# Experts stage of a two-layer kernel: inverse roots ahead of GpSimd's constants, the shared expert's products on VectorE between the router's tables, its sums kept and added in the slot loop

**Trace summary.** How to read it: one execution, slowest core, us unless ns; L and a number is a source line. 1 busy time by engine, 2 the same in 40 slices (tenths; PEclk the granted TensorE clock), 3 DMA queues, 4 the chain that set the end, 5 groups by cost and what they waited for, 6 DMA issues and landing times. The chain is left out here.

```text
span 1524.4 us, 28562 instructions
## 1 busy us (share of the span) xinstructions
PE 1450.3 (95%) x10037; PEld 1275.5 (84%) x10037; DVE 1002.2 (66%) x2354; ACT 845.0 (55%) x1983; POOL 568.9 (37%) x587
## 2 busy tenths in 40 slices
PE   5999997999999999999999999999998988999977
PEld 4899986898998998998999999999996866777755
DVE  4577864787687786786787777776775693222226
ACT  5788874665565565565565565565554222454335
POOL 2122320332232332332333233233234436777753
PEclk8999998999999999999999999999999799999999
DMA  3010100000000000000000000000001823333336
GB/s 115 7 37 2 43 9 22 8 15 8 8 15 8 8 15 8 8 15 8 8 17 5 8 22 1 8 22 1 5 1 59 207 49 111 102 104 104 101 123 237
DMA packets 47817, 63.02 MB, mean 41 GB/s; under 512 B 13232, under 2 KB 34560, under 8 KB 47552
## 3 DMA queue, kind: packets, MB, share of 16 engines
q1 hardware_dynamic: 40096, 40.49, 8.6%
q0 software_dynamic: 7584, 20.72, 4.4%
HBM read 44.54 MB, written 16.65 MB: 40 GB/s over the span
## 5 line engine op out<-in xcount | busy, mean ns | idle before, releaser
L1146 POOL TENSOR_TENSOR a_prob<-a_prob,a_inv 128x256 f32<-128x256 f32 (+6 forms) x224 | 282.9, 1269 | 563.0 <-DVE a_inv L1120 562.7
L1038 ACT ACTIVATE a_pthi<-psum 128x512 fp32r<-128x512 f32 (+3 forms) x384 | 180.1, 491 | 204.0 <-PE psum L1002 203.8
L1084 DVE TENSOR_TENSOR a_ptlo<-psum,a_pthi 128x512 fp32r<-128x512 f32 (+3 forms) x384 | 203.9, 549 | 51.9 <-ACT a_pthi L1038 50.9
L1065 ACT ACTIVATE a_prob<-psum,a_nmx 128x256 f32<-128x256 f32 (+6 forms) x224 | 178.1, 796 | 54.3 <-DVE a_nmx L1115 32.7
L1115 DVE TENSOR_REDUCE a_nmx<-psum 128x1 f32<-128x1024 f32 (+7 forms) x256 | 191.0, 752 | 9.0 <-ACT a_prob L1065 0.5
L1002 PE MATMUL psum<-ident,a_prob 128*128 128x128 f32 x1120 | 153.7, 274 | 3.0 <-ACT a_prob L1065 2.4
L1002 PEld LDWEIGHTS psum<-ident,a_prob 128*128 128x128 f32 x1120 | 129.5, 141 | 11.2 <-ACT a_prob L1065 3.0
L42 PE MATMUL psum<-a_qkhi 128*128 128x512 f32 (+4 forms) x384 | 137.6, 358 | 0.0
L44 PE MATMUL psum<-a_pthi,a_vlo 128*128 128x512 f32 (+3 forms) x384 | 132.6, 345 | 0.0
L43 PE MATMUL psum<-a_ptlo,a_vhi 128*128 128x512 f32 (+3 forms) x384 | 132.5, 345 | 0.0
L42 PE MATMUL psum<-a_pthi,a_vhi 128*128 128x512 f32 (+3 forms) x384 | 132.4, 345 | 0.0
(11 more groups left out here) (334 smaller groups left out, 4029.7 us busy)
## 6 DMA issues: line engine op xcount, KB each, us to landing
e_wr<-picked_rows SPq DMA_DIRECT2D x16, 512.0 KB, 9.6
e_wr<-in_moe_w SPq DMA_DIRECT2D x8, 512.0 KB, 6.0
g_xf<-in_xT SPq DMA_DIRECT2D x8, 256.0 KB, 3.8
x<-g_x SPq DMA_DIRECT2D x8, 256.0 KB, 2.1
aw_in<-in_aw_v SPq DMA_DIRECT2D x8, 256.0 KB, 2.8
aw_in<-in_aw_q SPq DMA_DIRECT2D x8, 256.0 KB, 2.7
aw_in<-in_aw_k SPq DMA_DIRECT2D x8, 256.0 KB, 2.8
aw_in<-in_aw_o SPq DMA_DIRECT2D x8, 256.0 KB, 2.8
```

What stands on the lines that cost most here:

```text
L1038: return nc.scalar.activation(out, of, ACT.Copy, scale=scale)
L1065: return nc.scalar.activation(probs(s)[:, 0:(t + 1) * P], scores(u, t), ACT.Exp, bias=stat(nmx, u, t), accum_out=stat(tot, u, t))
L1084: return nc.vector.tensor_tensor(out, of, hi.bitcast(F32), ALU.subtract)
L1146: nc.gpsimd.tensor_tensor(x, x, stat(inv, u, t).broadcast_to([P, (t + 1) * P]), ALU.mult).then_inc(pool_s, 1)
```

**Old kernel.**

| what | before |
|---|---|
| median of 3 runs | 1523.68 us (1522.68 to 1524.38) |
| the profiled execution | 1526.22 us |
| its span | 1524.4 us |
| mean granted TensorE clock | 0.974 of full |
| PE busy | 1450.3 us (95%) |
| DVE busy | 1002.2 us (66%) |
| ACT busy | 845.0 us (55%) |
| POOL busy | 568.9 us (37%) |

**Reference program.**

```python
x2 = rmsnorm(hid, ln2_w).reshape(-1, h)                    # 2048 x 256
probs = jax.nn.softmax(x2 @ gate_w.T, axis=-1)             # 16 experts
top_w, top_i = jax.lax.top_k(probs, 4)
top_w = top_w / jnp.sum(top_w, axis=-1, keepdims=True)
wfull = jnp.sum(jax.nn.one_hot(top_i, 16) * top_w[..., None], axis=1)
gu = jnp.einsum('th,eih->tei', x2, w1); g, u = gu[..., :176], gu[..., 176:]
down = jnp.einsum('tei,ehi->teh', jax.nn.silu(g) * u, w2)
routed = jnp.einsum('te,teh->th', wfull, down)
sgu = x2 @ sh_gu_w.T                                       # shared expert, 352 wide
shared = jax.nn.silu(sgu[..., :352]) * sgu[..., 352:] @ sh_down_w.T
return hid + (routed + shared)       # then a layer norm, and x is added
```

**Patch.** The inverse roots of the first four steps come first on POOL, later ones follow each rounding four steps ahead; all constants but one, and the rounding of the shared weights, move behind or between them. ACT's squares run four steps ahead of its copies instead of two. DVE forms the shared products itself, from PSUM, at fixed places among the table operations, so that ACT's copy of the up part is gone. The products of the one-hots on PE are placed anew. The shared sums go to a buffer of their own (8 halves), and DVE adds them to y in the slot loop, one after every fourth slot, where POOL did so. The tile table is made ahead of the scatter rows. Sixteen fp32 matmuls of 256 columns, whose result nobody reads, stand between the slot loop and the final sums.

```diff
-        diag_k = [nc.alloc_sbuf_tensor_at(f"e_diag{k}", [P, TT, P], F32, offset=keep["xx_at"] + k * 4 * TT * P)
+        diag_k = [nc.alloc_sbuf_tensor_at(f"e_diag{k}", [P, TT, P], F32, offset=keep["xx_at"] + (k + 2) * 4 * TT * P)
                   for k in range(TOPK - 2)]
+        shared_outs = nc.alloc_sbuf_tensor_at("e_shared_out", [P, DC, NB * BT], F32, offset=keep["xx_at"])
         wide_rows = [wr[:, t, 0:TOPK * D].rearrange("p (k n) -> p k n", k=TOPK) for t in range(TT)]
         x2t = [tb(f"e_x2t{k}", [P, 2, D]) for k in range(XB)]
...
-        up = [x2t[k][:].rearrange("p i n -> p (i n)") for k in range(2)]
-        staged = [x[:].rearrange("p i n -> p (i n)") for x in (x2t[2], junk)]
...
+
+        def shared_out(t, i):
+            return shared_outs[:, i, t * BT:t * BT + BT]
...
             made(nc.gpsimd.memset(half[:], -0.5))
-            root(0)
-            root(1)
+            for u in range(4):
+                root(u)
+            for u in range(UN):
+                pool.wait_ge(S["x2f"], u + 1)
+                nc.gpsimd.tensor_copy(xhi[:, :, u * 2 * P:u * 2 * P + 2 * P], x2f[u % 2]).then_inc(S["x2_hi"], 1)
+                if u + 4 < UN:
+                    root(u + 4)
+                if u == 3:
+                    pool.wait_ge(S["shared_weights_loaded"], 16)
+                if 3 <= u < 5:
+                    nc.gpsimd.tensor_copy(w_hi[:, u - 3, :], w_in[:, u - 3, :]).then_inc(S["whi"], 1)
+
             made(nc.gpsimd.memset(ones[:], 1.0))
...
-            pool.wait_ge(S["shared_weights_loaded"], 16)
-            for k in range(2):
-                nc.gpsimd.tensor_copy(w_hi[:, k, :], w_in[:, k, :]).then_inc(S["whi"], 1)
-            for u in range(UN):
-                if u + 2 < UN:
-                    root(u + 2)
-                pool.wait_ge(S["x2f"], u + 1)
-                nc.gpsimd.tensor_copy(xhi[:, :, u * 2 * P:u * 2 * P + 2 * P], x2f[u % 2]).then_inc(S["x2_hi"], 1)
-
...
-            def shared_act(n):
-                pool.wait_ge(S["s_up"], n + 1)
-                if n >= 2:
-                    pool.wait_ge(S["s_down"], n - 1)
-                nc.gpsimd.tensor_tensor(af[n % 2][:], up[n % 2], sg[n % 2][:], ALU.mult).then_inc(S["s_act"], 1)
-
-            def add(t):
-                for i in range(2):
-                    pool.wait_ge(S["s_staged"], 2 * t + i + 1)
-                    yb = y[:, 4 * t + 2 * i:4 * t + 2 * i + 2, :].rearrange("p t n -> p (t n)")
-                    nc.gpsimd.tensor_tensor(yb, yb, staged[i], ALU.add).then_inc(S["s_add"], 1)
-
...
-            for n in range(HC):
-                if n == HC - 1:
-                    pool.wait_ge(S["index_made"], 1)
-                    for k in range(XB):
-                        pool.wait_ge(s_rows[k], 16 * len(range(k, UN, XB)))
-                    for j in range(3):
-                        gather(j)
-                shared_act(n)
-                if n < 4:
-                    nc.gpsimd.memset(wr[:, 4 * n:4 * n + 4, 2 * GU + D:RW], 0.0).then_inc(S["tails_zeroed"], 1)
-                if n % 3 == 1 and n > 1:
-                    add(n // 3 - 1)
-            for j in range(3, AHEAD):
+            for k in range(4):
+                nc.gpsimd.memset(wr[:, 4 * k:4 * k + 4, 2 * GU + D:RW], 0.0).then_inc(S["tails_zeroed"], 1)
+            pool.wait_ge(S["index_made"], 1)
+            for k in range(XB):
+                pool.wait_ge(s_rows[k], 16 * len(range(k, UN, XB)))
+            for j in range(AHEAD):
                 gather(j)
-            add(NB - 1)
             for j in range(NS):
...
                 if n >= 2:
-                    pe.wait_ge(S["s_up"], n - 1)
+                    pe.wait_ge(S["s_act"], n - 1)
...
             for n in range(HC):
                 if n + 1 < HC:
                     gate_up(n + 1)
-                if 5 <= n <= 8:
-                    pairs(2 * (n - 5))
+                if n == 5:
+                    pairs(1)
+                if n == 7:
+                    pairs(3)
+                if n == 8:
+                    pairs(5)
+                if n == 10:
+                    pairs(7)
                 down_shared(n)
                 if n == 2:
                     ranks()
-                if 5 <= n <= 8:
-                    pairs(2 * (n - 5) + 1)
+                if n == 4:
+                    pairs(0)
+                if n == 6:
+                    pairs(2)
+                if n == 7:
+                    pairs(4)
+                if n == 9:
+                    pairs(6)
...
+            for _ in range(16):
+                nc.tensor.matmul(bank(3, 0, E * E), ident[:], lower_e[:].rearrange("p a e -> p (a e)"), start=True, stop=True)
+
...
-            for step in range(UN + 2):
+            for step in range(UN + 4):
                 if step < UN:
                     squares(step)
-                if step >= 2:
-                    copies(step - 2)
+                if step >= 4:
+                    copies(step - 4)
...
             def stage(t):
                 act.wait_ge(S["s_down"], 3 * t + 3)
-                if t == 0:
-                    act.wait_ge(s_rows[2], 16 * len(range(2, UN, XB)))
-                else:
-                    act.wait_ge(S["s_add"], 2 * t)
                 for i in range(2):
-                    nc.scalar.activation(staged[i], bank(4 + i), ACT.Copy).then_inc(S["s_staged"], 1)
+                    nc.scalar.activation(shared_out(t, i), bank(4 + i), ACT.Copy).then_inc(S["s_staged"], 1)
 
             for n in range(HC):
+                if n % 3 == 1 and n > 1:
+                    stage(n // 3 - 1)
                 act.wait_ge(S["s_gu"], n + 1)
                 if n >= 2:
                     act.wait_ge(S["s_act"], n - 1)
-                nc.scalar.activation(sg[n % 2][:], bank(n % 2), ACT.Silu)
-                if n < 2:
-                    act.wait_ge(s_rows[n], 16 * len(range(n, UN, XB)))
-                nc.scalar.activation(up[n % 2], bank(2 + n % 2), ACT.Copy).then_inc(S["s_up"], 1)
-                if n % 3 == 1 and n > 1:
-                    stage(n // 3 - 1)
+                nc.scalar.activation(sg[n % 2][:], bank(n % 2), ACT.Silu).then_inc(S["s_silu"], 1)
             stage(NB - 1)
...
-                if 4 <= step < 6:
-                    dve.wait_ge(S["whi"], step - 3)
-                    nc.vector.tensor_tensor(w_lo[:, step - 4, :], w_in[:, step - 4, :], w_hi[:, step - 4, :].bitcast(F32),
-                                            ALU.subtract).then_inc(S["wlo"], 1)
+                if 7 <= step < 9:
+                    k = step - 7
+                    dve.wait_ge(S["whi"], k + 1)
+                    nc.vector.tensor_tensor(w_lo[:, k, :], w_in[:, k, :], w_hi[:, k, :].bitcast(F32), ALU.subtract).then_inc(S["wlo"], 1)
...
-            def one_hots(h):
+            def low_hots(h):
                 if h >= 2:
...
+            def high_hots(h):
...
-            def indices():
+            def tokens_of_slots():
                 dve.wait_ge(S["pairs_of"], 8)
                 link(nc.vector.tensor_scalar(dest[:], bank(6, 80, 160), float(P), -1.0, ALU.mult, ALU.add))
                 link(nc.vector.tensor_tensor(pair_i[:], dest[:], bank(6, 0, 80), ALU.add))
                 nc.vector.tensor_scalar(tok_i[:], pair_i[:], TT * P - 1, None, ALU.bitwise_and).then_inc(S["index_made"], 1)
+
+            def rows_of_slots():
...
             softmax()
             dve.wait_ge(S["constants"], NCONST + 5)
-            for k in range(TOPK):
-                choose(k)
+            def shared_act(n):
+                dve.wait_ge(S["s_silu"], n + 1)
+                if n >= 2:
+                    dve.wait_ge(S["s_down"], n - 1)
+                nc.vector.tensor_tensor(af[n % 2][:], bank(2 + n % 2), sg[n % 2][:], ALU.mult).then_inc(S["s_act"], 1)
+
+            shared_act(0)
+            choose(0)
+            shared_act(1)
+            choose(1)
+            choose(2)
+            shared_act(2)
+            choose(3)
             chosen()
+            shared_act(3)
             bases()
             slots()
-            for h in range(8):
-                one_hots(h)
-            indices()
+            shared_act(4)
+            low_hots(0)
+            high_hots(0)
+            shared_act(5)
+            low_hots(1)
+            high_hots(1)
+            low_hots(2)
+            shared_act(6)
+            high_hots(2)
+            low_hots(3)
+            shared_act(7)
+            high_hots(3)
+            low_hots(4)
+            high_hots(4)
+            shared_act(8)
+            low_hots(5)
+            high_hots(5)
+            low_hots(6)
+            shared_act(9)
+            high_hots(6)
+            low_hots(7)
+            shared_act(10)
+            high_hots(7)
+            tokens_of_slots()
+            shared_act(11)
             tile_experts()
+            rows_of_slots()
 
...
             act_mul(0)
+            def add_shared(t, i):
+                dve.wait_ge(S["s_staged"], 2 * t + i + 1)
```

(9 more changed lines are left out.)

**Forecast.** The prediction took PE to bound the kernel nearly everywhere, waiting in the experts' opening. Its terms, 4 + 4 (of 9, clock) + 8 + 1 = 17 us, gave 1507 us, between 1499 and 1515.

**After the run.** The kernel now needs 0.97% less time.

The changed kernel takes 1509.54 us (median of 4, 1508.26 to 1511.27) against 1524.03 us before (median of 4, 1522.68 to 1524.45). The ratio is 0.9903, with a 95% interval of 0.989 to 0.9915: 14.5 us faster. The profiled executions spanned 1524.4 and 1506.5 us, 17.9 us apart: the one of the changed kernel was the fastest of its four, and the one of the kernel before (1526.22 us) was slower than the four runs above.

What follows compares the result with a forecast made beforehand.

Steps and rivals of the forecast that it cites:

- The opening: Experts' opening: roots moved ahead close PE's 2.7 us gap; 4 us for starting earlier plus 4 of 9 for the clock.
- the earlier start: Experts' opening: with the roots ahead, PE's 2.7 us idling for scaled rows should close, giving 4 us.
- the clock: Experts' opening: clock at 0.50 for 20 us; if it stays up, up to 9 us more, counted as 4.
- The shared stage: Shared stage: fixed placement lets PE and DVE run nearly full; 8 of 15 us, after 3 us waiting for the tile table.
- about 10 us back on DVE: Shared stage: with POOL quiet, DVE's operations stretch less, offsetting 8.2 us of products, so DVE's total stays level.
- The slot loop: Slot loop: stays bound by PE; DVE's eight adds fit there, with no term in the sum.
- The tail: Tail: clock 0.50 to 0.67 when sums start; sixteen matmuls fit the wait and give 1 to 2 us, counted as 1.

**Why the prediction was right in its sum and wrong in three of its terms.**

**The sum.** It forecast 17 us, 1507 us, between 1499 and 1515. The measured time is 1509.54 us, 14.5 us faster, ratio 0.9903 (0.989 to 0.9915). That the sum came out so near is in part luck: one term was 4.3 us too small, and one that was put at nothing cost 4.7.

**The main cause.** Moving the shared expert's products from GpSimd to VectorE, with PE's and ScalarE's orders that fit it, is the larger part: with all of the change but its opening, the kernel took 1515.5 us against 1524.2, 8.7 us less. The opening alone gave 5.1. In the profiled executions the shared stage (from the first gate-and-up matmul to the first turn of gathered rows) shrank from 78.7 to 66.4 us. Two things are seen in it. VectorE's stream, from the copy of the logits to the index of tokens, took 63.6 us before and 61.7 after, though the change had put eleven products of 0.69 us (7.6 us) into it. And what was left behind that index fell from 14.9 to 4.5 us, since the shared pieces no longer lag behind the tables. The orders alone bring a part of the second at most: with both orders made in the old kernel and the products left on GpSimd, the stage took 74.5 us in its profiled execution and 9.3 us of it were left behind the index, but the stream up to the index took 65.0 us, the last product still stood behind the gathers and cost PE 4.9 us, and the median time was 1523.6 against 1524.6 us (ratio 0.9989, 0.9977 to 1.0002). With the products on VectorE and only the staging order put back, the stage was 4.5 us longer and the kernel took 1512.7 us. The gain needs the move, and the orders become worth something through it.

**The opening** was forecast at 4 us for the earlier start and 4 of a possible 9 for the clock. It gave 7.2 us in the trace; with the opening alone changed it took 23.0 us instead of 30.4, and the whole kernel 5.1 us less. The sum of the two terms held, their split did not. The third turn came 2.9 us earlier, but PE then waited 2.9 us in four new waits, about as long as the one of 2.7 us that had gone, so PE idled no less in all and the term for the earlier start came to nothing. All of the gain is the clock: PE's work in the opening took 20.3 us instead of 27.7. Before, the clock was 0.50 from 1180 to 1200 us, behind the wait of 2.7 us; after, turns ran at 1.00 up to 1187 us. It fell all the same, behind a new wait of 2.0 us for the scaled rows, for which POOL's rounding of the weights stood ahead of the work of the rows: a mean of 0.58 in 1187 to 1190.4 us and 0.50 up to 1194.

**The shared stage** was forecast at 8 us of 15 to be had (12 of PE's idling, 3 of a lowered clock), and gave 12.3: this term was mis-sized. PE's idling gave 7.9 (11.5 us before, 3.6 after), and its work took 4.4 us less, with a mean clock of 0.97 instead of 0.93. The forecast expected about 10 us back on DVE (VectorE) once POOL (GpSimd) was quiet. By the means of eight groups before and after it was 12.0 us up to the index (the one-hot compare eqA 8 times 0.41, the others 0.1 to 0.5 each time, two integer operations 1.0 and 1.1). That reading holds in direction: twelve GpSimd additions put beside the tables lengthened the stage by 4.9 us, and the one-hot compare (eqA) went from 816 to 979 ns; in the old kernel it was 1222. They brought back less than half of what was seen, so the size of this share in the 12.3 us is not settled. In the old kernel GpSimd had also added to y four times ahead of the index. The hold-up is visible operation by operation in the kernel before: the choosing's compare, 0.43 us alone, took 1.44 beside a product on POOL, while the next operation, also of two SBUF inputs, took 0.42 beside a memset of POOL, which reads nothing.

```profile
1205.15 1.29 POOL L1356 TENSOR_TENSOR e_af<-e_x2t,e_sg 128x512 f32<-128x512 f32 x1 [6.36 <-ACT e_x2t L1629]
1205.28 1.44 DVE L1754 TENSOR_TENSOR r_eq<-r_top,r_wk 128x256 f32<-128x256 f32 x1
...
1206.38 0.95 POOL L1387 MEMSET e_wr<- 128x1024 f32 x1
...
1206.76 0.42 DVE L1755 TENSOR_TENSOR r_eq<-r_eq,r_rank 128x256 f32<-128x256 f32 x1
```

The Trainium skill, SBUF — State Buffer, section "SBUF: two separate sides", says that VectorE and GpSimd share one port pair, that it is an exclusive lock for a whole instruction, and that of VectorE's operations those in a 2-port mode want it, and those with two SBUF inputs against a GpSimd operation that reads SBUF. The traces agree: the product with one input in PSUM stayed at 689 ns beside the added work, the compare did not, and the memset held up nothing.

**The slot loop** was forecast to stay as it was, and this step failed: it gave back 4.7 us. DVE's eight additions are not the cause: from 1280 to 1440 us PE is busy in every microsecond, and the pace is 2.49 us a slot before and after. Nearly the whole loss is at the start. From the first turn to the fifth slot's expert matmuls it took 10.4 us before and 15.0 after. The tile table, which had been ready 8.9 us before PE came, and the gathers now end the stage (PE waited 1.8 us for the table, ahead of the loop, where the forecast had allowed 3), the idling was followed by a clock of 0.50 for 1260 to 1266 us, and the first expert matmuls took 2.71 us instead of 1.45. With PE kept busy by seven idle matmuls the clock stayed at 1.00, that start took 13.5 us and the loop 202.0 instead of 204.5. So the clock cost 1.5 of the 4.6 us lost at the start, and 3.1 stayed, among them a wait of 1.6 us for the third gather. The chain of work that ended last runs through that gather in the changed kernel too. There it was issued 0.4 us behind a 2 MB load and landed 7.4 us later. In the kernel before, the first four gathers, issued 1.9 us and more ahead of that load, landed in 2.7 to 3.1 us, and one issued 1.9 us behind it took 7.7. That the load delays them is read from these rows; no kernel with the load moved was run.

**The tail** was forecast to gain 1 to 2 us, and took 1.8 less. Without the sixteen matmuls between the loop and the sums it was 1.5 us longer, and the clock at the first sums was 0.50 instead of 1.00. The tail took 45.1 to 45.7 us in five traces with these matmuls and 46.6 to 47.1 in five without, so the stretch shows their worth; the whole kernel was 0.8 us slower without them, which is within the spread of the totals.

**What to carry to other kernels.**

When two engines touch the same memory side by side, price a move by what the quiet engine frees on the other as well as by its own cost: here 7.6 us of products fitted into a stream that ended 1.9 us sooner. An order of instructions has no worth by itself: the same staging order left the stage as long as it was while another stream set the pace, and shortened it by 4.5 us once it did not. After shortening a stage, look at what had been ready early behind it: the next stage's tables and loads can become the new wait. A wait of TensorE can cost more than its length through the clock: in the opening PE idled as long as before, and all of the 7.2 us came from work done at the higher clock. And when two terms of a forecast miss in opposite directions, the sum does not show it: cut the time at the same points in every trace, and judge each stretch by itself.

**What the runs showed of the hardware.**

A 2.0 us wait of PE was followed by some 7 us at a lowered clock (a mean of 0.58, then 0.50). In the steps ahead of it PE waited 0.3 us each, and the clock stayed at 1.00. A gather issued within half a microsecond of a 2 MB load landed 7.4 us later; the median of the ten in that stretch was 4.0 us, and in the kernel before the first four, issued ahead of that load, took 2.7 to 3.1. Beside twelve added GpSimd additions a VectorE compare of two bf16 SBUF inputs rose from 816 to 979 ns in the mean, and a product with one input in PSUM stayed at 689.
